# Causal masks added by VectorE instead of TensorE, and GpSimd work moved between units, in two attention layers with a mixture of experts

## The edit

The mask matmul (identity times a bfloat16 mask, added in the PSUM bank) goes from both kinds of scores; VectorE instead adds the float32 mask to the corner in PSUM, and its maximum waits for that. `on_pool` holds for the 512-wide units of both layers. A scatter event is one indirect DMA instead of four, and GpSimd no longer waits for it in place but before it next writes `k_both`. In layer two the splits of the output weights are at units 19 to 28 of their own step instead of 3 to 7 of the next one, and the routing pieces and `keep_rows` stand at later units.

```diff
 def on_pool(unit):
-    return NORM_POOL and unit >= start_of(FIRST) and query_tile(unit) == QT - 1
+    return NORM_POOL and query_tile(unit) == QT - 1
...
-    {0: [("project", 3, 0)], 2: [("project", T_V, 0)], 3: [("split_o", 0, -1)],
-     4: [("turn_v", 0, 0)], 5: [("split_o", 1, -1)], 6: [("split_o", 2, -1)],
-     7: [("split_o", 3, -1), ("values", 3, -1)],
+    {0: [("project", 3, 0)], 2: [("project", T_V, 0)], 4: [("turn_v", 0, 0)], 7: [("values", 3, -1)],
...
+     15: [("values", 0, 0)], 17: [("project", 0, 1)], 19: [("split_o", 0, 0)], 20: [("split_o", 1, 0)],
+     21: [("project", 1, 1)], 23: [("values", 1, 0)], 25: [("split_o", 2, 0)], 26: [("project", 2, 1)],
+     28: [("split_o", 3, 0)], 31: [("values", 2, 0)]},
...
-                 *spread("keep_rows", 2, (24, 25, 27, 28)))
+                 *spread("keep_rows", 3, (10, 12, 13, 14)))
...
-         *spread("route_rows", 1, (6, 7, 8, 9)), ("route_turn", 1, 10, 0), ("route_turn", 1, 12, 1),
-         ("logits", 1, 17), ("route_logits", 1, 18), ("route_exp", 1, 19), *spread("route_top", 1, (20, 21, 22, 24)),
-         ("ranks", 1, 26), *spread("route_slots", 1, (27, 28, 29)), ("scatter", 2, 4, 0), ("scatter", 3, 4, 1))
-TABLE_EARLY = spread("table_early", 2, (1, 2, 3, 6))
+         *spread("route_rows", 1, (6, 8, 10, 12)), ("route_turn", 1, 17, 0), ("route_turn", 1, 19, 1),
+         ("logits", 1, 25), ("route_logits", 1, 27), ("route_exp", 1, 29), *spread("route_top", 2, (1, 3, 5, 6)),
+         ("ranks", 2, 10), *spread("route_slots", 2, (12, 13, 15)),
+         *spread("scatter", 2, (18, 21, 22, 24, 26, 27, 29, 30)))
+TABLE_EARLY = spread("table_early", 2, (17, 18, 20, 21))
...
@@ take_projected on GpSimd, before it writes k_both
+                for b in range(B):
+                    if sent[b]:
+                        pool.wait_ge(scattered[b], 16 * sent[b])
...
-                for tile in range(2 * half, 2 * half + 2):
-                    for n in range(TOPK):
-                        i = b * QT + tile
-                        pool.indirect_dma_start(out=slot_rows, out_offset=bass.IndirectOffsetOnAxis(
-                            ap=slot_of[n][:, i:i + 1], axis=0), in_=rtok[:, tile, :], in_offset=None)\
-                            .then_inc(scattered[b], 16)
-                pool.wait_ge(scattered[b], 16 * TOPK * 2 * (half + 1))
+                tile, n = which // TOPK, which % TOPK
+                i = b * QT + tile
+                pool.indirect_dma_start(out=slot_rows, out_offset=bass.IndirectOffsetOnAxis(
+                    ap=slot_of[n][:, i:i + 1], axis=0), in_=rtok[:, tile, :], in_offset=None)\
+                    .then_inc(scattered[b], 16)
+                sent[b] += 1
...
@@ scores on TensorE (pair_scores likewise)
-                pe.matmul(dst[:, 0:w], qT[:, h, q * P:w], kT[:, step % 2, 0:w], start=True, stop=False)
-                pe.matmul(dst[:, q * P:w], identity_b[:, :], causal_b[:, :], start=False, stop=True)\
+                pe.matmul(dst[:, 0:w], qT[:, h, q * P:w], kT[:, step % 2, 0:w], start=True, stop=True)\
                     .then_inc(scores_ready, 1)
...
@@ VectorE
+            def mask(unit):
+                w = (query_tile(unit) + 1) * P
+                dve.wait_ge(scores_ready, unit + 1)
+                corner = score_bank[unit % N_SCORE][:, w - P:w]
+                dve.tensor_tensor(corner, corner, causal[:, :], ALU.add).then_inc(scores_masked, 1)
+                masked[0] += 1
...
             def maximum(unit):
                 i = unit % N_PROB
-                dve.wait_ge(scores_ready, unit + 1)
+                dve.wait_ge(scores_masked, masked[0])
...
@@ VectorE's loop over the units, ahead of the inverse of unit n - 2
+                if n < ALL_UNITS:
+                    mask(n)
```

More of the change, by code:

```diff
@@ L116 @@
      15: [("values", 1, 0)]},
-    {0: [("project", 3, 0)], 2: [("project", T_V, 0)], 3: [("split_o", 0, -1)],
-     4: [("turn_v", 0, 0)], 5: [("split_o", 1, -1)], 6: [("split_o", 2, -1)],
-     7: [("split_o", 3, -1), ("values", 3, -1)],
+    {0: [("project", 3, 0)], 2: [("project", T_V, 0)], 4: [("turn_v", 0, 0)], 7: [("values", 3, -1)],
      9: [("project", T_K, 1)], 11: [("output", 0, -1)], 14: [("output", 1, -1)],
-     15: [("values", 0, 0)], 17: [("project", 0, 1)], 21: [("project", 1, 1)], 23: [("values", 1, 0)],
-     26: [("project", 2, 1)], 31: [("values", 2, 0)]},
-)
-JOIN = {3: [("split_o", 0, -1), ("values", 2, -1)], 4: [], 5: [("split_o", 1, -1), ("turn_v", 0, 0)]}
+     15: [("values", 0, 0)], 17: [("project", 0, 1)], 19: [("split_o", 0, 0)], 20: [("split_o", 1, 0)],
+     21: [("project", 1, 1)], 23: [("values", 1, 0)], 25: [("split_o", 2, 0)], 26: [("project", 2, 1)],
+     28: [("split_o", 3, 0)], 31: [("values", 2, 0)]},
+)
+JOIN = {3: [("split_o", 0, -1), ("values", 2, -1)], 4: [], 5: [("split_o", 1, -1), ("turn_v", 0, 0)],
+        6: [("split_o", 2, -1)], 7: [("split_o", 3, -1), ("values", 3, -1)]}
 def spread(kind, step, units):
@@ L157 @@
               ("logits", 0, 7), ("route_logits", 1, 0), ("route_exp", 1, 1), *spread("route_top", 1, (2, 3, 4, 5)),
-              ("ranks", 1, 6), *spread("route_slots", 1, (7, 8, 9)), ("scatter", 2, 2, 0), ("scatter", 2, 4, 1),
+              ("ranks", 1, 6), *spread("route_slots", 1, (7, 8, 9)), *spread("scatter", 2, (1, 1, 2, 2, 3, 3, 4, 4)),
               *spread("table_late", 2, (2, 3, 4, 5)))
@@ L425, in program @@
         scores_ready = sem("scores_ready")
+        scores_masked = sem("scores_masked")
         max_ready = sem("max_ready")
@@ L709, in take_projected @@
                 pool.wait_ge(k_ready, step + 1)
-            normalised = [0]
+            normalised, sent = [0], [0] * B
             def normalise(unit):
@@ L719, in normalise, with scatter @@
                 normalised[0] += 1
-            def scatter(b, half):
-                if b == 0 and half == 0:
+            def scatter(b, which):
+                if b == 0 and which == 0:
                     pool.wait_ge(rows_cleared, 16 * len(CLEARS))
                 pool.wait_ge(slots_ready, TOPK * (b + 1))
-                for tile in range(2 * half, 2 * half + 2):
-                    for n in range(TOPK):
-                        i = b * QT + tile
-                        pool.indirect_dma_start(out=slot_rows, out_offset=bass.IndirectOffsetOnAxis(
-                            ap=slot_of[n][:, i:i + 1], axis=0), in_=rtok[:, tile, :], in_offset=None)\
-                            .then_inc(scattered[b], 16)
-                pool.wait_ge(scattered[b], 16 * TOPK * 2 * (half + 1))
+                tile, n = which // TOPK, which % TOPK
[4 more added lines that the diff above has]
+                sent[b] += 1
             def route(n):
@@ L887, in pair_scores @@
                     pe.matmul(score_bank[(unit + i) % N_SCORE][:, 0:w], qT[rows, j, q * P:w],
[L888 to L891, removed]
+                              k_both[rows, step % 2, j // 2, 0:w], start=True, stop=True).then_inc(scores_ready, 1)
             def turn(unit):
@@ L1356, in rotate @@
                         .then_inc(q_ready if t < T_K else k_ready, 1)
+            masked = [0]
+            def mask(unit):
[4 more added lines that the diff above has]
+                masked[0] += 1
             def maximum(unit):
                 i = unit % N_PROB
-                dve.wait_ge(scores_ready, unit + 1)
+                dve.wait_ge(scores_masked, masked[0])
                 dve.tensor_reduce(negmax[:, i:i + 1], score_bank[unit % N_SCORE][:, 0:(query_tile(unit) + 1) * P],
```

## The program it belongs to

```python
# layer one
scores = jnp.einsum('bgrqd,bgkd->bgrqk', qg, k) * scale
mask = jnp.where(jnp.tril(jnp.ones((S, S), bool)), 0.0, -jnp.inf)
attn = jax.nn.softmax(scores + mask, axis=-1)
out = jnp.einsum('bgrqk,bgkd->bgrqd', attn, v)
...
# layer two
scores = jnp.where(causal, scores, jnp.finfo(scores.dtype).min)
attn = jax.nn.softmax(scores, axis=-1)
h = x + attention(rmsnorm(x, ln1_w), wq, wk, wv, wo)
return h + moe(rmsnorm(h, ln2_w), gate_w, w1, w2, w3)
# moe
probs = jax.nn.softmax(t @ gate_w, axis=-1)
topw, topi = jax.lax.top_k(probs, TOPK)
```

## Where the time went without the edit

| | |
|---|---|
| time, median of 3 runs | 2039.33 us (2037.27 to 2043.47) |
| the profiled execution | 2038.89 us, its span 2037.1 us |
| busy over the span | TensorE 1848.6, VectorE 1406.7, ScalarE 1305.7, GpSimd 961.2 us |
| chain that ended last | TensorE 64%, VectorE 15%, ScalarE 8%, issue 6%, GpSimd 5% |
| line 890, masks of layer two on TensorE, start | first at 658.1 us, last at 1521.7 us |
| line 717, GpSimd's scalings, 512 wide | 128, 133.8 us busy, mean 1056 ns |

### Its profile

The page is one execution under the profiler, slowest core; times in us unless marked ns, Lnnn a source line. Parts: engine busy times, 40 slices in busy tenths (PEclk is TensorE's granted clock), DMA queues, the critical chain, the costliest instruction groups (busy, mean ns, idle before and its releaser), DMA issues.

```text
span 2037.1 us, 38193 instructions
## 1 busy us (share of the span) xinstructions
PE 1848.6 (91%) x12148; PEld 1406.1 (69%) x12148; DVE 1406.7 (69%) x3638; ACT 1305.7 (64%) x3744; POOL 961.2 (47%) x1132
## 2 busy tenths in 40 slices
PE   4999999999999999999889988999887899999980
PEld 3677777777777666666556655666557799999970
DVE  6988988988886656566546665466554777777756
ACT  3666566656656777777667767677665577777750
POOL 5534534534543443345444543443324555555545
PEclk9999999999999999999989999999999899999995
DMA  3112211311200000000110010000023466555523
GB/s 108 59 57 73 99 58 59 113 58 58 79 27 27 27 27 27 27 27 27 37 37 27 27 37 27 27 27 11 22 104 120 166 217 216 205 195 204 194 94 113
DMA packets 88030, 160.08 MB, mean 79 GB/s; under 512 B 5184, under 2 KB 60992, under 8 KB 87872
## 3 DMA queue, kind: packets, MB, share of 16 engines
q1 hardware_dynamic: 84800, 149.72, 21.5%
q0 software_dynamic: 3072, 8.39, 1.3%
HBM read 127.16 MB, written 30.93 MB: 78 GB/s over the span
## 4 chain that ended last, share of the span: by engine, by line
PE 64%; DVE 15%; ACT 8%; issue 6%; POOL 5%; DMA 1%; POOLq 0%; ACTq 0%; SPq 0%; DVEq 0%
PE bank L913 7%; PE bank L898 7%; PE bank L887 6%; PE bank L1021 4%; PE bank L1023 4%; PE bank L1022 4%; PE bank L908 4%; PE bank L928 3%; PE bank L929 3%; PE bank L930 3%; DVE times_sin L1344 3%; DVE probs L1537 3%; PE bank L837 2%; PE bank L839 2%; PE bank L838 2%
## 5 line engine op out<-in xcount | busy, mean ns | idle before, releaser
L1140 ACT ACTIVATE probs<-bank,negmax 128x128 f32<-128x128 f32 (+3 forms) x768 | 411.2, 535 | 233.2 <-DVE negmax L1361 231.2
L1361 DVE TENSOR_REDUCE negmax<-bank 128x1 f32<-128x128 f32 (+3 forms) x768 | 365.8, 477 | 191.5 <-PE bank L890 171.4
L1151 ACT ACTIVATE probsT<-bank 128x128 f32<-128x128 f32 (+3 forms) x768 | 339.1, 442 | 222.0 <-PE bank L898 218.8
L898 PE MATMUL bank<-identity,probs 128*128 128x128 f32 x1920 | 327.5, 279 | 56.8 <-ACT probsT L1151 29.9
L675 POOL TENSOR_TENSOR w_lo<-w_qkv,w_hi 128x256 fp32r<-128x256 f32 x192 | 162.3, 845 | 372.5 <-ACT w_hi L1079 346.0
L1537 DVE TENSOR_SCALAR probs<-probs,rinv 128x128 f32<-128x128 f32 (+3 forms) x640 | 304.1, 475 | 0.1
L898 PEld LDWEIGHTS bank<-identity,probs 128*128 128x128 f32 x1920 | 215.5, 143 | 120.3 <-issue 61.3
L1021 PE MATMUL bank<-slot_hi,w_hi 128*128 128x256 f32 x736 | 211.1, 287 | 16.1 <-POOL w_lo L746 12.4
L689 POOL TENSOR_TENSOR times_cos<-projected,cosT 128x512 f32<-128x512 f32 x80 | 118.3, 1479 | 227.1 <-ACT projected L1117 225.2
L1023 PE MATMUL bank<-slot_hi,w_lo 128*128 128x256 f32 x736 | 210.1, 286 | 0.0
L1022 PE MATMUL bank<-slot_lo,w_hi 128*128 128x256 f32 x736 | 210.1, 285 | 0.0
(11 more groups left out here) (197 smaller groups left out, 4627.9 us busy)
## 6 DMA issues: line engine op xcount, KB each, us to landing
w_even<-w_in_dram SPq DMA_DIRECT2D x36, 1024.0 KB, 7.1
w_odd<-w_in_dram SPq DMA_DIRECT2D x33, 1024.0 KB, 7.2
slot_rows<-router_T SPq DMA_DIRECT2D x35, 512.0 KB, 5.5
w_qkv<-wa_in_dram SPq DMA_DIRECT2D x16, 768.0 KB, 4.3
w_qkv<-wb_in_dram SPq DMA_DIRECT2D x16, 768.0 KB, 4.3
w_o<-oa_in_dram SPq DMA_DIRECT2D x16, 512.0 KB, 4.4
w_o<-ob_in_dram SPq DMA_DIRECT2D x16, 512.0 KB, 3.9
slot_tok<-slot_rows SPq DMA_DIRECT2D x23, 256.0 KB, 8.3
```

The costliest lines, as they stand in the source:

```text
L898: mm = pe.transpose(turn_bank[unit % N_TURN][:, k * P:(k + 1) * P], probs[:, unit % N_PROB, k * P:(k + 1) * P], identity[:, :])
L1140: act.activation(probs[:, i, 0:w], score_bank[unit % N_SCORE][:, 0:w], ACT.Exp, bias=negmax[:, i:i + 1], accum_out=rowsum[:, i:i + 1]).the ...
L1151: act.activation(probsT[:, j % 2, i, 0:q + 1, q * P:(q + 1) * P], turn_bank[unit % N_TURN][:, 0:(q + 1) * P].rearrange("p (k n) -> p k n", ...
L1361: dve.tensor_reduce(negmax[:, i:i + 1], score_bank[unit % N_SCORE][:, 0:(query_tile(unit) + 1) * P], AX_X, ALU.max, negate=True).then_inc( ...
```

## Measured

Change in run time: +1.4%.

| | before | after |
|---|---|---|
| time, median | 2038.84 us (2037.27 to 2043.47) | 2068.82 us (2065.88 to 2070.31) |
| ratio, 95% interval | | 1.014 (1.0122 to 1.0158) |
| span of the profiled execution | 2037.1 us | 2064.0 us |
| busy: TensorE, VectorE, GpSimd | 1848.6, 1406.7, 961.2 us | 1834.1, 1596.1, 1018.2 us |

The kernel became 1.4% slower, 30 us, where 36 us less were forecast. VectorE has 189 us more work, TensorE 15 us less.

The account below looks back on a forecast made before the run. TensorE was taken to set the end in both attention layers, with VectorE also binding layer one after the change. Layer one 0, layer two's masks -31, scatters and splits -5: -36 us, 2003 us, between 1978 and 2040.

Parts of the forecast that it names:

- The mask is hidden: Layer two: 228 masks bring VectorE to about 293 of 400 us, so TensorE's 31 us come back nearly in full.
- I expect nothing of the 15 us: Layer one: VectorE reaches 376 of 400 us, as much as TensorE keeps; both bind, so TensorE's relief gains nothing.
- TensorE gets back 15 + 31 us: Mask matmuls removed: 256 x 0.06 = 15 us in layer one, 512 x 0.06 = 31 us in layer two.
- The 64 scalings moved to GpSimd relieve VectorE by 30 us: VectorE loses 64 scalings of 0.47 us each, which cost GpSimd 1.06 us each.
- Some 5 us: Layer two: scatters without GpSimd's wait, and output weights split elsewhere, should give back this much.
- The way to the other side: VectorE wholly binds layer one, which grows some 50 us; layer two gives 31; 2058 us; chance of slower 0.13.

## Afterwards

### Why the prediction was wrong

The forecast was 2003 us, 36 less than before; the kernel took 2069, 30 more. The main cause is shown: adding the 768 masks on VectorE costs 64 us against a kernel with no mask, while the mask matmuls on TensorE cost 19 (ratios to the kernel before: 1.014 after the change, 0.9824 with no mask, 0.9917 with the masks alone back on TensorE). Layer by layer the 27 us between the profiled executions are: masks on VectorE in place of TensorE +31 in layer one and +14 in layer two, 64 scalings of layer one on GpSimd +12, scatters, splits and routing at other units of layer two -34, the rest of the span +4.

- **"The mask is hidden" in layer two, since VectorE has room.** This step failed. VectorE had room, and after the change it was still busy for only 634.62 of 843 us there. But a mask of 0.29 us stands between the scores and the maximum of each unit, and the exponential waits for both. The masks cost layer two 24 us against no mask; a maximum of 0.34 us for each unit, put where nobody waits for its result, cost 6, with VectorE as busy (630.66 us). Free time of an engine tells what it can carry beside the path, not on it.
- **Layer one: both engines bind, "I expect nothing of the 15 us".** This failed too: layer one grew by 43 us, and neither engine is full in it (TensorE is busy for 601.37 and VectorE for 594.40 of 669 us). VectorE's load was counted too low, 39 us more over layer one where 57 came (537.26 to 594.40 us): the masks took 74.5 us, and operations that overlap with GpSimd's got longer. Its idle time was taken to be there for the masks, and was so in part only. Against the masks on TensorE its busy time in layer one rose by 63 us; 32 of these went into idle time and 31 made the layer longer. Of the 75 us for which it still stood idle, 50 are waits for ScalarE's copy of the attention's output (70.6 us with the masks on TensorE). A maximum of 0.34 us for each unit beside the path cost 18 us there, the masks 37.
- **TensorE gets back 15 + 31 us, 0.06 us from start to start.** Mis-sized. Leaving the mask matmuls out, with nothing in their place, gave 6 and 10 us by layer, 19 in all. TensorE's busy time fell by 14 and 18 us, so in layer two the price of a mask was too high already, and in each layer 8 us of that turned into waiting.
- **The 64 scalings moved to GpSimd relieve VectorE by 30 us.** They took 35 us from it in layer one, but its busy time fell by 5.6 us only (537.3 to 531.6, masks on TensorE both times) or not at all (594.59 and 594.40, masks on VectorE both times): the last addition of the rotation of q, which reads two SBUF tensors, went from 712 to 1070 ns. Layer one got 9 to 12 us longer by it with the masks on TensorE, and 4 us with the masks on VectorE. That VectorE and GpSimd operations lengthen one another was said, but not put into the sum.
- **"Some 5 us" from the scatters and splits.** The mechanism was right and the size was not: 34 us. TensorE's wait for probabilities that GpSimd scales, from which the 5 us were taken, fell from 26.0 to 7.4 us over layer two with the moves made and the masks on TensorE, and its busy time by 10 us. GpSimd's wait for a scatter was counted, 6.1 us per 400, but not the 5.1 us in which it issues four in a row ahead of that wait, nor the splits behind it, nor the granted clock, which is 0.92 in the 100 us with the first scatters (from 957 us) and 0.97 in the like 100 us (from 970 us) with the moves made. How much each of the moves gave stays open.
- **That layer two got faster, as forecast, was luck.** 36 us were forecast there and 20 came: 34 from the moves less 14 from the masks, not 31 from the masks and 5 from the moves.
- **The way to the other side**, that VectorE binds layer one and it grows by some 50 us, ended at 2058 us. It named the right layer and nearly the right size (43 us), but not by the right reason: it had VectorE full, which it is not, gave layer two the 31 us, and made some 50 us of its own 39 + 34 = 73 us of added work without saying how. Its chance of 0.13 looks too low all the same: the chain of waits before had 15% of VectorE, and in layer one, from 424 to 430 us, it ran through VectorE nearly without a break.

### What to carry to other kernels

Before work moves to an engine that has room, see whether it lands on the path between two engines, or beside it: here 0.29 us for each unit on the path cost 64 us, and 0.34 us beside it 28. What the engine gives up is sized by leaving the work out altogether, since part of it only turns into waiting: of 46 us counted for the mask matmuls 19 came back. And a change of several parts is read layer by layer, from first to last start of a line: a loss of 43 us and a gain of 20 stood in one number, and the gain was 34 less 14.

### What was not expected of the hardware

- VectorE's addition of a mask in place in PSUM takes the same in both layers, 291 and 292 ns for 128 columns in the mean, and no more than 300 ns in any of the 768, with GpSimd busy for about half of the time. The Trainium skill, "VectorE: DVE Perf Modes", section "The TRN2 errata — SBUF-src ops pay a fixed extra latency per instruction", gives (N + 151) / 0.96 ns for a float32 addition of two tensors of N columns, stated for 512 and 2048; for 128 columns that makes an estimate of 291 ns, and the trace agrees, with one input and the output in PSUM.
- The last addition of the rotation of q, 512 columns from two SBUF tensors, went from 712 to 1070 ns in the mean when GpSimd got 64 scalings more. That one line took back 23.6 of the 34.8 us that VectorE had been relieved of.
- A maximum over 192 numbers from SBUF, read as two rows of 96, took 344 ns, longer than the 273 ns of a maximum over 128 from PSUM in layer one of the same kernel, so the estimate of 0.28 us was too low.
